# New orders for the steps of a two-layer transformer's pipeline, and a later landing time for gathered sums in the planner

## What was changed

Every offset of `EARLIER` but those of turn -1 has a new value, so that the planner arrives at other orders and other banks; and the step that gathers the softmax sums counts as landing 3.4 us (first attention) or 6.0 us (second) after its issue, where it was 2.8 us for both. No step is added, dropped or given another duration. The offsets came from a search outside the kernel, whose plays are said to keep a TensorE clock that follows its load by stretches; of that search nothing is in the program but its result. The offsets of turns 2 to 6 and the line of the gather:

```diff
 EARLIER = {
...
-    2: {'P0': 99, 'P1': 117, 'V0': -119, 'V1': -55, 'begin0': -92, 'begin1': 117, 'close0': -132, 'close1': -120, 'down': 14, 'exp': -56,
-        'fc': -39, 'front0': -55, 'front1': -38, 'gate': 100, 'keys': 43, 'kv': 46, 'kw': -126, 'lin': 89, 'ln0': -63, 'ln2': -33,
-        'ln3': -51, 'ln4': -31, 'mask0': -106, 'mask1': -149, 'max0': 34, 'max1': -41, 'nw': -45, 'out0': 6, 'out1': -104, 'parts0': 101,
-        'parts1': 60, 'state': 39, 'store': -116, 'tok0': 24, 'tok1': -22, 'u': 30, 'wT': 36, 'ws': -25, 'x0': -101},
...
+    2: {'P0': 30, 'P1': 2, 'V0': -16, 'V1': -119, 'begin0': -30, 'close0': -106, 'close1': -54, 'down': 135, 'exp': -80, 'fc': -39,
+        'front0': -55, 'front1': -103, 'gate': -4, 'keys': -54, 'kv': 99, 'kw': -119, 'lin': 71, 'ln0': -24, 'ln2': -128, 'ln3': -96,
+        'ln4': -68, 'mask0': 152, 'mask1': -41, 'max0': -86, 'max1': -87, 'nw': 37, 'out0': 58, 'out1': -113, 'parts0': 65, 'parts1': 11,
+        'state': -169, 'store': 57, 'tok0': -18, 'tok1': -109, 'u': -84, 'wT': -20, 'ws': 74, 'x0': 166},
...
             self.add("ACT", f"close{L}", ("cp", L, q), 0.62, [("PE", ("V", L, 4 * q + 3)), ("DVE", ("C", L, 0, last))][0:1 + q // 2]
                      + ([("DVE", ("C", 0, 1, 3))] if L == 1 else [("PE", ("lo", 2))]))
-            self.add("ACT", f"close{L}", ("zc", L, q), 0.8, [("ACT", ("cp", L, q))], late=2.8)
+            self.add("ACT", f"close{L}", ("zc", L, q), 0.8, [("ACT", ("cp", L, q))], late=3.4 + 2.6 * L)
             if q % 2 == 0:
                 continue
             self.add("DVE", f"close{L}", ("C", L, h, 0), 0.56, [("ACT", ("zc", L, q))])
```

## The computation

```python
x = x + L0_attn(layernorm(x))   # 16 heads; segment-local softmax, plus linear attention with states of 64-token segments
x = x + L0_ffn(layernorm(x))    # fp4: activations and weights quantised in blocks of 16; 256 -> 704 (gate, up) -> 256
x = x + L1_attn(layernorm(x))   # causal softmax with ALiBi; LoRA on q, k, v
x = x + L1_ffn(x)               # own layer norm; 256 -> 1024 -> 256, weights dequantised from integers, SiLU; x + 0.5 z
```

## The kernel as it stood

| | us |
|---|---|
| median of 3 runs | 1868.2 (1862.24 to 1869.08) |
| profiled execution, its own time | 1875.64 |
| its span in the trace | 1873.6 |
| TensorE busy, matmuls (share of span) | 1594.4 (85%) |
| VectorE busy | 1382.5 (74%) |
| ScalarE busy | 880.2 (47%) |
| GpSimd busy | 339.2 (18%) |
| mean granted TensorE clock | 0.917 of full |

### One profiled run, no edit

One profiled execution on the slowest core, in us unless ns is written; L12 is line 12 of the kernel. 1 busy time (PEld: TensorE's weight loads), 2 busy tenths in 40 slices (PEclk: granted clock), 3 DMA queues, 4 the chain that ended last, 5 costly groups with the idle time before them and its releaser, 6 DMA issues. The chain is left out here.

```text
span 1873.6 us, 30864 instructions
## 1 busy us (share of the span) xinstructions
PE 1594.4 (85%) x10576; PEld 898.1 (48%) x10576; DVE 1382.5 (74%) x3936; ACT 880.2 (47%) x2123; POOL 339.2 (18%) x643
## 2 busy tenths in 40 slices
PE   3775787978989789988999889997899889897896
PEld 1343434444554535544464535544465445545454
DVE  6895786868858687778877787677877686687634
ACT  2651184626725276434736266352745355452341
POOL 2141022300222011310313012310213101230020
PEclk9797889988999889998999979998899989898898
DMA  9416007060334203350241403351041603300500
GB/s 202 57 42 96 12 3 95 21 75 13 53 62 55 43 7 60 56 86 13 37 72 35 61 13 59 59 72 26 16 66 38 85 13 42 59 17 10 69 31 12
DMA packets 102809, 90.94 MB, mean 49 GB/s; under 512 B 28991, under 2 KB 94959, under 8 KB 102639
## 3 DMA queue, kind: packets, MB, share of 16 engines
q1 hardware_dynamic: 83326, 67.48, 25.6%
q10 hardware_dynamic: 19328, 21.50, 4.1%
HBM read 26.16 MB, written 4.72 MB: 16 GB/s over the span
## 5 line engine op out<-in xcount | busy, mean ns | idle before, releaser
L901 PE MATMUL ps<-ST 111*128 111x256 bf16 (+7 forms) x1024 | 282.9, 332 | 92.0 <-DMA ST<-PT 40.6
L1285 ACT ACTIVATE E<-ps,NM 128x256 f32<-128x256 f32 (+3 forms) x512 | 258.6, 515 | 85.6 <-DVE NM L1625 43.7
L1669 DVE TENSOR_REDUCE TM<-ps 128x1 f32<-128x384 f32 (+3 forms) x384 | 215.1, 594 | 95.7 <-PE ps L902 93.1
L1618 DVE TENSOR_REDUCE BM<-ps 128x8 f32<-128x512 f32 (+2 forms) x384 | 228.0, 594 | 23.2 <-PE ps L902 21.7
L1884 POOL TENSOR_SCALAR_AFFINE_SELECT E<-E 128x512 f32<-128x512 f32 x128 | 84.8, 663 | 826.9 <-ACT E L1303 826.7
L901 PEld LDWEIGHTS ps<-ST 96*128 96x128 bf16 (+1 forms) x1024 | 105.9, 105 | 250.4 <-ACT E L1285 71.7
L902 PE MATMUL ps<-M,idb 128*128 128x128 bf16 x1024 | 219.8, 238 | 0.0
L1317 ACT ACTIVATE E<-ps 128x1024 f32<-128x1024 f32 (+3 forms) x256 | 167.2, 703 | 68.1 <-PE ps L1006 34.9
L1894 POOL TENSOR_SCALAR_AFFINE_SELECT E<-E 128x256 f32<-128x256 f32 x256 | 125.8, 499 | 397.1 <-ACT E L1317 394.6
L1141 PE MATMUL ps<-WgT,hTB 128*128 128x352 f32 x512 | 172.3, 493 | 10.9 <-ACT mlp L1404 9.3
L1141 PEld LDWEIGHTS ps<-WgT,hTB 128*128 128x128 f32 x512 | 103.8, 207 | 73.1 <-issue 17.4
(11 more groups left out here) (171 smaller groups left out, 2746.7 us busy)
## 6 DMA issues: line engine op xcount, KB each, us to landing
ST<-PT SPq DMA_DIRECT2D x384, 128.0 KB, 8.1
QV<-z_rows ACTq DMA_DIRECT2D x64, 128.0 KB
xn_keys<-in_x ACTq DMA_DIRECT2D x8, 512.0 KB, 4.3
xA<-in_x ACTq DMA_DIRECT2D x8, 512.0 KB, 3.9
QV<-QV SPq DMA_DIRECT2D x32, 128.0 KB, 2.1
out<-xC ACTq DMA_DIRECT2D x8, 512.0 KB, 6.7
w<-in_fc_q SPq DMA_DIRECT2D x2, 1024.0 KB
KVB<-YT SPq DMA_DIRECT2D x64, 28.0 KB, 2.1
```

What stands on the lines that cost most here:

```text
L901: pe.matmul(d, ST[0:K, 0, p, c * P:(c + 1) * P], ST[0:K, 1, p, 0:w], start=True, stop=False)
L1285: ins = act.activation(E[:, i % 4, jj, 0:w], slot(now, key)[:, n * T // 2:n * T // 2 + w], ACT.Exp, bias=NM[:, i % 4, jj:jj + 1], accum_ou ...
L1618: return bm, counted(dve.tensor_reduce(bm, d.rearrange("p a (g n) -> p a g n", n=SEG), X, ALU.max))
L1669: dve.tensor_reduce(TM[:, c, positions], d, X, ALU.max, negate=True).then_inc(frees(now, key), 1)
```

## Expected

TensorE was taken to bound the kernel, with VectorE close behind. Gains of 16 us from gathered-sum waits, 5 us in steady turns and 2 us in the first two turns sum to 23 us, so 1845 us, range 1808 to 1879.

## Timing with the edit

The edit cost 1.4% of the run time.

The changed kernel took 1892.9 us, the median of 4 runs (1889.63 to 1903.61), against 1868.64 us (1862.24 to 1873.33): a ratio of 1.0142, 95% interval 1.009 to 1.0195. It is slower by 24.3 us, outside the forecast range, and on the other side.

A forecast was written before the change was run, and what follows sets the result against it.

The forecast's parts named there:

- VectorE's waits for gathered sums go: At reciprocals over the run: other VectorE work comes ahead; a third of 50.0 us of waits gained, 16 us.
- Better mixing at turn starts: Starts of five steady turns: score steps mix better with other TensorE work, gaining 1 us in each.
- 2 us in the first two turns: Turns that fill the pipeline: better mixing of score steps with other TensorE work gains 2 us together.
- The strongest way to the other side: TensorE's path, five steady turns and twice elsewhere: new waits cost 27 us, giving 1895 us; slower by over 0.5% 0.19.

## Afterwards

### Why the prediction was wrong

An attention is closed by a chain: a DMA gathers the softmax sums, VectorE inverts them, SyncE writes the inverses out to memory, ScalarE issues their return (two transfers of 128 KB), and VectorE multiplies by what came back. Steady turns are turns 2 to 6, in which all stages work.

- The main cause of the 24 us: the new orders put the return of the inverses, DMAs that ScalarE issues, where ScalarE must stand for it. In each of the five steady turns ScalarE reaches that step for the first attention while the write-out it needs, issued just behind twelve placement transfers, takes 5.9 to 7.2 us to land (1.7 to 2.2 before); it stands 5.4 to 5.9 us and TensorE 3.8 to 4.3, together 19.9 us. In turn 8 the inversion comes later than before and the return stands behind the store of the output, and TensorE waits 7.6 us. With ScalarE's return and VectorE's product with it moved later in the steady turns the ratio to the kernel before fell from 1.0142 to 1.0039 (1.0015 to 1.0063); with turn 8's inversion moved ahead of the last output additions and its return ahead of the store as well, it fell to 1.0004 (0.9984 to 1.0024). With turn 8's inversion alone moved, that turn kept 116.8 us (109.5 before the change).
- "VectorE's waits for gathered sums go, and a third of their 50.0 us, 16 us, is gained" (a third is 16.7), and with better mixing that was the whole sum. The waits went, to the last one, and a gain of this kind was there: the gaps of TensorE behind VectorE's waits for the second attention's closing fell from 34.1 to 18.1 us over the steady turns. That this is the 16 us of the sum is luck, as the third was a guess: 38.1 of the 50.0 us stood ahead of TensorE's longest gap in each of these turns, and the wait became shorter and moved one transfer on, to the return. The step that failed is that the sum put the waits which a new order makes at nothing. Of gaps over 2 us, the steady turns got the 19.9 us behind ScalarE and 13.4 us more ahead of score matmuls that wait for placements (18.6 against 5.2); turn 8 became 7.0 us longer. The change raised the landing time of the gather alone. The write-out and the return behind it kept their estimates (2.6 and 3.0 us in the planner), and the trace of before already had 16.4 us of waits for the return. The Trainium skill ("DMA: Bandwidth & Descriptors", section "Issuing engines are not separate DMA queues") says that transfers started by different engines run on the same 16 DMA engines and interleave. The trace agrees: the second attention's return, issued by ScalarE as SyncE's placements went out (162.3 and 162.5 us into turn 3), was waited for until 173.8 us, 11.6 us after its issue, where the last return of turn 8, with the store of the output but no placements beside it, was waited for 5.4 us.
- "Better mixing at turn starts, 1 us in each steady turn." This held, and more of it than was put down: in the 47 us that begin some 6 us into a steady turn the clock was 0.89 to 0.94, where it was 0.80 to 0.89 before, and TensorE's idle time in pieces of at most 2 us fell by 13.4 us over the five turns. It was lost within the same turns. The new order has three longer TensorE gaps of 3.4 to 3.9 us (at 68, 111 and 172 us of turn 3), where the old one has, that late in the turn, one of 5.8 and two of 1.2; and TensorE's busy time rose by 8.7 us with the same instructions, which the prediction had at nothing too. What raised it was not tried. Two executions of each order, us in all for the five steady turns:

| orders of the steady turns | turns | TensorE gaps over 2 us | its other idle time | its busy time |
|---|---|---|---|---|
| old | 1083.8, 1082.3 | 39.2, 37.4 | 74.8, 77.5 | 969.8, 967.4 |
| new | 1096.5, 1093.2 | 56.6, 55.2 | 61.4, 61.3 | 978.5, 976.7 |
| new, the first attention's return met later | 1074.1, 1079.8 | 32.7, 34.1 | 64.8, 73.2 | 976.7, 972.5 |

- "2 us in the first two turns." The idle times of 60.7 and 37.4 us that this rested on were read in windows cut at the wrong places: the first held turns -1 and 0, the second nearly all of turn 1. Turns 0 and 1 came to -3.0 us in the two traces, but turn 0 took from 185.4 to 198.5 us in six executions with the same new order of that turn, so nothing is read from it. The 182.5 us of the old order is one execution, and whether turn 0 became longer stays open.
- The strongest way to the other side was named with its time, 1895 us: a wait like that for a gathered sum, on TensorE's path in five steady turns and twice elsewhere. That is nearly what came (1892.9), with a return in place of a gather and turn 8 for the two others. Its mechanism is the one that came; that the number is so near is in part luck, since other gaps went and came beside these. The evidence for a low chance was thin: the sum took the old waits as gain, and no row could show the new ones, as all rows were of the old order.
- That both halves of the change belong together was not seen. With the landing time alone the kernel took 2007.03 us (one execution) against 1874.42: an offset decides which of two steps goes first only in a sum with the other estimates.

What stays open: the gaps at 111 and 172 us, each at a transfer too (the placements `ST<-PT` and the second attention's return), were in nearly every steady turn of all runs with the new steady orders; in the changed kernel they come to 18.6 and 18.1 us, together about what the old orders lost in gaps over 2 us (39.2). What they cost was not tried. Nor was either of the two steps moved in the steady turns tried alone, or turn 8's return alone.

### What to carry to other kernels

When a planner's landing time for one transfer is corrected, look at the next transfers of the same chain, which run beside the same traffic; otherwise the wait only moves. In an engine's strict list the issue of a DMA that waits for another DMA is a wait of that engine: put it where the engine has nothing urgent behind it, not where the transfer might be ready first. Offsets found by a search hold only with the estimates they were found with, so compare such orders by true turn starts and by the waits each makes, and not by the waits that the old one loses alone.

### What the runs showed of the hardware

TensorE's clock can fall behind a gap, so that a gap costs more than itself. The first two windows are the gap near 722 us of the changed kernel and a stretch just behind it; the third is the output projection of its turn 8, behind the gap of 7.6 us:

```profile
720.30:724.30 4.00, 0.19 (x3) 0.04 (x2) 0.26 (x2) 0.82 (x3) 0.00 (x0) 1.00 0.27 44
725.40:728.80 3.40, 3.40 (x12) 1.61 (x9) 3.11 (x10) 2.60 (x10) 0.00 (x0) 0.54 0.09 31
1836.30:1842.80 6.50, 6.42 (x16) 4.89 (x16) 1.29 (x4) 0.00 (x0) 0.00 (x0) 0.58 0.00 0
```

The same projection in the kernel before:

```profile
1822.70:1826.50 3.80, 3.73 (x17) 2.96 (x16) 0.85 (x2) 0.00 (x0) 0.00 (x0) 1.00 0.41 138
```

TensorE had done 0.19 us of work in 4.00 at a granted clock of 1.00 (2.4 GHz); when work came back, 3.40 us of it ran at 0.54, mostly at the lower level of 1.2 GHz. In turn 8 the output projection behind the gap of 7.6 us took 6.4 us at 0.58, where it took 3.7 at 1.00 before the change. In the sum over the steady turns this does not show: TensorE was busy there for 978.5 and 976.7 us in two executions with such a gap behind ScalarE in each turn, and for 976.7 and 972.5 us in two without it.
